# Preparing the queries of batches 4 to 7 earlier within a batch's loop, and moving three small operations from GpSimd to VectorE

### What does this kernel compute?

```python
x = x + tanh(g_ffn[0]) * L0_ffn(layernorm(x))       # 32 experts, the best 8 of each token are summed
q = heads(layernorm(x) @ Wq.T + bq)                 # per batch: 256 tokens, 16 heads of 16
k = heads(ctx @ Wk.T + bk)
v = heads(ctx @ Wv.T + bv)
scores = einsum('bhqd,bhkd->bhqk', q, k) / 4
attn = softmax(where(abs(i - j) <= 64, scores, -inf))
x = x + tanh(g_xattn[1]) * (attn @ v @ Wo.T + bo)   # then the second feed-forward
```

### What was edited?

`early(b)` holds for b = 2 to 5 (PLAIN is 4, B is 8), so for the queries of batches 4 to 7. In these the moments go from step 4 to 1, the shift from 5 to 2, the rows from 5 to 3, the transposition from 6 to 4, its split from 6 to 5, and the projection from behind the loop, after `values(b, par, 4)`, to its step 7. On GpSimd the inverse root comes after two transfers of a batch where six and the bias stood ahead of it. `add_bias`, `keys_lo` and all of `values_lo` but that of batch 1 (and 0) go to VectorE; keys_lo and values_lo of the batches prepared ahead of the loop stay.

```diff
+        def early(b):
+
+            return PLAIN - 2 <= b < B - 2
...
                 if 1 <= b < 5:
-                    add_fetched(b + 3, 3, 5)
-                add_bias(b)
+                    add_fetched(b + 3, 3, 4)
+                if early(b):
+                    inverse_root(7 + b, 2 * b + 4, 2 * b + 6)
...
                 if 1 <= b < 5:
-                    add_fetched(b + 3, 5, 6)
-                if b + 2 < B:
+                    add_fetched(b + 3, 4, 6)
+                if b + 2 < B and not early(b):
                     inverse_root(7 + b, 2 * b + 4, 2 * b + 6)
-                    keys_lo(b + 2)
...
-                if b + 1 < B:
-                    values_lo(b + 1, 1 - par)
                 if b == 0:
+                    values_lo(1, 1)
...
-                    if n == 5 and within(b + 2):
+                    if n == (3 if early(b) else 5) and within(b + 2):
                         query_rows(b + 2)
-                    if n == 6 and within(b + 2):
+                    if n == (5 if early(b) else 6) and within(b + 2):
                         query_turn_hi(b + 2, par)
...
+                    if n == (1 if early(b) else 4) and within(b + 2):
+                        query_moments(b + 2)
                     if n == 4 and within(b + 2):
-                        query_moments(b + 2)
-                    if n == 6 and later(b):
+                        keys_lo(b + 2)
+                    if n == 6 and b and within(b + 1):
+                        values_lo(b + 1, 1 - par)
+                    if n == 0 and later(b):
+                        add_bias(b - 1)
+                    if n == (5 if early(b) else 6) and later(b):
                         add_attention(b - 1)
-                    if n == 5 and within(b + 2):
+                    if n == (2 if early(b) else 5) and within(b + 2):
                         query_shift(b + 2)
-                    if n == 6 and within(b + 2):
+                    if n == (5 if early(b) else 6) and within(b + 2):
                         query_turn_lo(b + 2, par)
...
                 if n == 4:
+                    add_bias(B - 1)
                     add_attention(B - 1)
...
-                    if n == 6 and within(b + 2):
+                    if n == (4 if early(b) else 6) and within(b + 2):
                         query_turn(b + 2)
+                    if n == 7 and early(b):
+                        project_queries(b + 2, par)
...
-                if within(b + 2):
+                if within(b + 2) and not early(b):
                     project_queries(b + 2, par)
```

More of the change, by code:

```diff
@@ L716, in values_lo @@
                                         V2[par][:, :, 0:DH], ALU.subtract).then_inc(v_ready, 1)
[L718 to L723, removed]
             def rows2_lo(n):
@@ L1655, in context_lo, with add_bias, keys_lo, values_lo @@
                                         ALU.subtract).then_inc(c_split, 1)
+            def add_bias(b):
+                dve.wait_ge(turns[1].rows_ready, b + 1)
+                xb = X[:, 2 * b:2 * b + 2, :]
+                nc.vector.tensor_tensor(xb, xb, tgb[:, 0, :].unsqueeze(1).broadcast_to([P, 2, D]), ALU.add)\
+                    .then_inc(bias_added, 1)
+            def keys_lo(b):
+                dve.wait_ge(kh_done, b + 1)
+                nc.vector.tensor_tensor(kl[b % 3], tk, kh[b % 3], ALU.subtract).then_inc(k_ready, 1)
+            def values_lo(b, par):
+                dve.wait_ge(v_hi_done, b + 1)
+                nc.vector.tensor_tensor(V2[par][:, :, HV:HV + DH], vt.rearrange("p (n d) -> p n d", d=DH),
+                                        V2[par][:, :, 0:DH], ALU.subtract).then_inc(v_ready, 1)
             def add_attention(b):
```

### What does the profiler show before the change?

The page is one execution under the profiler, slowest core; times in us unless marked ns, Lnnn a source line. Parts: engine busy times, 40 slices in busy tenths (PEclk is TensorE's granted clock), DMA queues, the critical chain, the costliest instruction groups (busy, mean ns, idle before and its releaser), DMA issues.

```text
span 1019.6 us, 22425 instructions
## 1 busy us (share of the span) xinstructions
PE 777.5 (76%) x7596; PEld 566.6 (56%) x7597; DVE 725.6 (71%) x1881; ACT 488.5 (48%) x772; POOL 544.4 (53%) x486
## 2 busy tenths in 40 slices
PE   4268288888888888424788787885886889999995
PEld 4134166777767776312355454553453466678884
DVE  6995886766766666656786866867668667757774
ACT  4577755555555555422554454553634622224332
POOL 4768517565675654278588578874203312306631
PEclk9578559999999999765797796796867799999998
DMA  7165406586565658473324244341000001112210
GB/s 270 40 214 158 132 13 194 171 260 171 155 185 174 175 170 123 136 246 105 117 74 67 33 59 58 48 57 27 2 2 32 32 1 43 63 47 82 82 53 22
DMA packets 59087, 104.29 MB, mean 102 GB/s; under 512 B 10176, under 2 KB 40896, under 8 KB 58880
## 3 DMA queue, kind: packets, MB, share of 16 engines
q0 software_dynamic: 22560, 47.47, 20.8%
q1 hardware_dynamic: 36448, 55.79, 16.6%
HBM read 73.34 MB, written 29.88 MB: 101 GB/s over the span
## 4 chain that ended last, share of the span: by engine, by line
PE 49%; DVE 19%; POOL 10%; issue 8%; DMA 8%; ACT 5%; SPq 0%; POOLq 0%; DVEq 0%; ACTq 0%
PE ps L2020 12%; PE ps L2021 12%; PE ps L2022 11%; DMA X<-y_rows,slot_of 4%; POOL HT L689 3%; PE ps L2146 3%; PE ps L2171 2%; POOL X L699 2%; PE ps L2314 2%; DVE X L1713 2%; PE ps L2282 1%; DVE nm L1649 1%; DMA qa<-h_rows,decs 1%; DVE shift L1731 1%; PE ps L2304 1%
## 5 line engine op out<-in xcount | busy, mean ns | idle before, releaser
L676 POOL DMA_INDIRECT HT<-h_rows,decs x120 | 116.0, 967 | 99.5 <-DVE tops L1566 43.7
L699 POOL DMA_INDIRECT X<-y_rows,slot_of x64 | 105.0, 1640 | 28.0 <-DMA X<-y_rows,slot_of 20.7
L975 ACT ACTIVATE stage<-ps 128x1024 f16<-128x1024 f16 x80 | 81.8, 1023 | 59.2 <-PE ps L2146 58.8
L689 POOL DMA_INDIRECT HT<-y_rows,slot_of x64 | 68.6, 1071 | 47.6 <-DMA y_rows<-HT 27.4
L1649 DVE TENSOR_REDUCE nm<-ps 128x4 f32<-128x768 f32 x64 | 61.0, 954 | 42.7 <-PE ps L2287 42.5
L1540 DVE SCALAR_TENSOR_TENSOR prod<-ps,act_s 128x256 f32<-128x256 f32 x80 | 34.0, 425 | 79.5 <-ACT act_s L981 79.5
L2020 PE MATMUL ps<-big,stage 128*128 x320 | 88.0, 275 | 0.3 <-ACT stage L975 0.3
L2021 PE MATMUL ps<-big,stage 128*128 x320 | 88.0, 275 | 0.0
L2022 PE MATMUL ps<-big,stage 128*128 x320 | 88.0, 275 | 0.0
L1086 ACT ACTIVATE TM<-ps 128x768 f32<-128x768 f32 x64 | 51.7, 807 | 75.1 <-PE ps L2314 74.3
L2020 PE MATMUL ps<-big,H_hi 128*128 (+1 forms) x272 | 74.2, 273 | 4.7 <-DVE H_lo L1850 3.2
(11 more groups left out here) (421 smaller groups left out, 2586.0 us busy)
## 6 DMA issues: line engine op xcount, KB each, us to landing
y_rows<-HT SPq DMA_DIRECT2D x80, 256.0 KB, 2.5
ew_raw<-in_wexp SPq DMA_DIRECT2D x14, 384.0 KB, 3.3
qa<-in_wexp SPq DMA_DIRECT2D x13, 384.0 KB, 3.4
TM<-in_wrest SPq DMA_DIRECT2D x9, 480.0 KB, 4.2
pc_raw<-in_wexp SPq DMA_DIRECT2D x7, 384.0 KB, 3.7
ew_raw<-in_wrest SPq DMA_DIRECT2D x5, 480.0 KB, 3.7
TM<-in_ctx SPq DMA_DIRECT2D x4, 512.0 KB, 8.2
X<-in_x SPq DMA_DIRECT2D x4, 512.0 KB, 8.9
```

The source lines that it names most:

```text
L676: nc.gpsimd.indirect_dma_start(out=G[s % BODY][:, HROW * j:HROW * j + HROW].bitcast(I32), out_offset=None, in_=h_rows, in_offset=bass.Indi ...
L689: nc.gpsimd.indirect_dma_start(out=Z[:, (g // 2) * TOP_K + k, :], out_offset=None, in_=y_rows, in_offset=bass.IndirectOffsetOnAxis(ap=slot ...
L699: nc.gpsimd.indirect_dma_start(out=X[:, t, :], out_offset=None, in_=y_rows, in_offset=bass.IndirectOffsetOnAxis(ap=slot_of[:, t * TOP_K + ...
L975: nc.scalar.activation(gT[:, q % 2, :], ps16[q % 2], ACT.Copy).then_inc(gt_done, 1)
```

### How fast was the old version?

| what | value |
|---|---|
| median of 3 runs | 1020.5 us (1017.26 to 1022.78) |
| profiled execution | 1021.29 us, span 1019.6 us |
| busy: PE, DVE, ACT, POOL | 76%, 71%, 48%, 53% of the span |
| granted TensorE clock, 610 to 620 us and 650 to 660 us | 0.52 and 0.57 of full |
| granted TensorE clock, 640 to 650 us | 1.00 of full |
| POOL busy of 230 us, from 500 to 730 us | 154.97 us |
| bias, L722, on POOL | 1848 ns median, x8 |
| keys' lower part, L711, on POOL | 2182 ns median, x6 |
| values' lower part, L715, on POOL | 1156 and 1202 ns median, x4 each |

### Faster or slower?

Faster: a run takes 2.7% less time than it did.

| | before | after |
|---|---|---|
| median of 4 runs | 1020.15 us (1017.26 to 1022.78) | 992.35 us (991.75 to 993.39) |
| ratio | | 0.9729, 95% interval 0.9701 to 0.9757 |
| span of the profiled execution | 1019.6 us | 990.0 us |

In the kernel after, lines of `attend` have other numbers: the maxima L1649 are L1645, the shift L1731 is L1745, the probabilities' lower part L1689 is L1703, the split of the queries L1634 is L1630, score rows L2282 and L2287 are L2303 and L2308, score columns L2314 are L2335, the transposition L2039 is L2060, the adding transfers L699 are L703.

What follows compares the result with a forecast made beforehand. GpSimd's transfers and VectorE's tail were taken to hold batches 2 to 5 at about 36 us, from 40.7: four times 4.7 is 19 us, with perhaps 1 lost in batches 0 and 1; 17 to 18 off, 1003 us, range 994 to 1014.

Steps and rivals of the forecast that it cites:

- GpSimd's pace: Batches 2 to 5: 16 transfers at 2.07 us (33 us) and a root of about 1 let GpSimd keep 34 to 35 us.
- A batch at 36 us, four times 4.7 us saved: Batches 2 to 5 go from 40.7 to about 36 us each, held by GpSimd's transfers and VectorE's tail: 19 us saved.
- VectorE's tail: VectorE's work behind a batch's last maxima, said to hold the batch at about 36 us together with GpSimd's transfers.
- the 1.9 us a batch: TensorE's wait for the split queries, about 1.9 us; with the earlier projection the split no longer holds up the next score rows.
- the clock: TensorE's clock, said to be granted at about half after its stall for the normalised rows.
- 1 us lost in batches 0 and 1: In batches 0 and 1, where VectorE is nearly full, the added work costs perhaps 1 us.
- one such row: The two-column shift on VectorE, 3.19 us while GpSimd works on the keys, should fall to a few tenths of a microsecond.
- the moved work as about even: VectorE gains about 2.7 us of work a batch and gets most of it back from stretched operations.
- The way to the other side: In-order VectorE waits at steps 1 and 2 for late transfers or root, 5 us a batch: 1026 us; slower had chance 0.04.

### Why was the prediction wrong?

The prediction had 1003 us, 994 to 1014; the kernel took 992.35. The direction was right, and so was the transfer queue as what held the longest batches before; how short a batch gets without that hold was not, and the sum was too small: 17 to 18 us forecast, 27.8 measured.

**The main cause of the measured time** is that three sums left GpSimd, whose queue of adding transfers decided when the next queries were ready. With that part of the change alone the kernel took 1000.95 us, 18.7 less than the kernel before beside it (15.5 by the ratio of the runs). The rest is the projection of the queries ahead of the batch's last values: with only that added to the moved sums, 992.16 us (985.48 to 998.28), the time of the full change. Moments, shift, rows and transposition at earlier steps add nothing that could be measured to those two; without the early projection the full change took 997.0 us. The shares depend on the order: the earlier steps alone, with the sums left on GpSimd, already gave 16.3 us.

**GpSimd's pace: nearly right, and partly by luck.** The prediction said that 16 transfers of 2.07 us and a root of about 1 us allow a batch each 34 to 35 us. After the change two late roots lie 35.3 us apart. But 2.07 is a miscount: between the starts at 652.59 and 681.57 lie 13 transfers after the first, not 14, which is 2.23 us each, with one long wait among them:

```profile
671.44 1.55 POOL L699 DMA_INDIRECT X<-y_rows,slot_of  x1 [0.34 <-DMA X<-y_rows,slot_of]
675.24 1.55 POOL L699 DMA_INDIRECT X<-y_rows,slot_of  x1 [2.25 <-DMA X<-y_rows,slot_of]
```

In the kernel after, 15 steps from transfer to transfer between the two roots (633.94 to 666.71) take 2.18 us each, and the step with the root in it, from 666.71 to 669.19, 2.48, so a root adds 0.3 us and not 1. A transfer priced too low and a root priced too high came out even.

**A batch at 36 us, four times 4.7 us saved: the step that failed most.** Batches are counted here from 0, and batch 3 is the pass that attends it. Batches 2 to 5 took 40.1 us each before (160.5 in all; 40.7 was read from three shifts) and 33.9 after: 24.9 us saved in place of 19, the largest part of the miss. The transfer queue was taken as the bound of all four, and 1 to 2 us were put on top for VectorE's tail. But the queue holds VectorE only where its root comes late, in batches 3 and 4; in batch 2 the root was not late, and in batch 5 no transfers are left. There a batch is as short as VectorE, ScalarE and TensorE make it: 31.7 us in batch 3, whose root was only 2.4 us late, and 32.2 in batch 5, against 37.7 and 38.7 before. The early projection took part in making that floor: from the copy of a batch's maxima to the first maxima of the next one went by in 5.4 us, with a late one in 8.6. The prediction named this effect, with the 1.9 us a batch that TensorE waited for the split queries before, and left it out of the sum; it measured 3.2. It did the same with the clock, which it had seen granted at about half after TensorE's stalls: the average over batches 2 to 5 rose from 0.80 to 0.90 of full, and the sum had no term for it. What the clock gave by itself stays open.

**1 us lost in batches 0 and 1: wrong in sign.** They were 2.7 us shorter, and 5.4 and 5.1 in the two kernels that have the same code in these batches and unread work on GpSimd only later. VectorE got 2.6 us a batch of new work, but its shift no longer waits out GpSimd's sums (3.19 and 2.08 us before in these two, 0.15 after), nor does it in any other batch. Over the stretch of the attention, from 500 to 790 us, the VectorE instructions that took at least 0.25 us longer than the shortest of their line and shape summed up to about 28 us of excess before and about 5 after. The prediction saw one such row and the moved work as about even; the excess was larger than the work, and VectorE's busy time fell by 12.9 us with 20 instructions more. That sums on GpSimd are what stretches them was tried: beside unread sums put on GpSimd a subtraction took 3.10 us, beside fills of nearly the same length (5.57 us against 6.22) 0.95. The Trainium skill, "GPSIMD Engine Reference", Elementwise — side-by-side cycle accounting, has GpSimd take 1.96 times as long as VectorE for a sum of two f32 inputs of 2048 elements; here the keys took 2.18 us there and 1.22 on VectorE, 1.8 times.

**Batch 6 and what follows: left out of the sum.** Batch 6 got 3.6 us shorter. Batch 7's queries were projected before it began, so the stretch at its head, from the copy of the maxima to the first new maxima, fell from 8.2 to 5.8 us, which is 2.4 of them. The part behind batch 6 got 2.2 shorter.

**The way to the other side: its mechanism was there, its price was not.** VectorE does stand still at step 2 for the root, 2.4 us in batch 3 and 4.6 in batch 4; 7 us in all, where the prediction's unlikely case had 5 a batch. The prediction held it unlikely because the transfers land before that step. They did, but the root stands in the same queue behind two transfers of the next batch, and these made it late. With the sums left on GpSimd and the steps early it waited 2.9, 7.5 and 3.8 us, and the kernel still took 1003.38 us, 16.3 less than before.

**What stays open.** With the sums left on GpSimd, how much of the 16.3 us is the early projection and how much the early root was not tried. The first 500 us, in which no moved instruction runs, took 3.8 us longer in the profiled execution after, and 3.4 to 8.5 us longer in those of the six experiments, which ran on other chips; the cause stays open.

### What carries over to other kernels?

A queue that paces a loop binds only in those passes in which it is late. Read each pass by itself, ask what the floor is once the queue has slack, and use that floor for the others. An in-order engine at the end of a pass is worth feeding early: the cheapest part of this change, one projection issued before work that waits for another engine, was worth as much as all of the steps moved with it, as far as the runs can tell. And count intervals, not rows, when a price is read from a timeline. When sums sit on GpSimd beside a busy VectorE, count the stretched instructions on VectorE as part of their price.

### What did the runs show of the hardware?

- A VectorE operation of two columns with both inputs in SBUF took 0.15 us alone and up to 3.19 us while GpSimd ran two sums in a row; one of 768 columns 0.95 and 3.10. Beside fills on GpSimd that operation took 0.95, and the operations around it that read PSUM took 0.96 and 0.75 us beside fills, 0.96 and 0.74 beside sums.
- TensorE's granted clock, averaged over batches 2 to 5, was 0.80 of full in the kernel before and 0.90 in the kernel after. The same code of batch 1 took 41.2 us at 0.75 and 38.6 us at 0.81.
- An adding gather issued by GpSimd held it 1.55 us and landed after 3.8 (medians, the kernel before); a plain gather of the same rows held it 0.96 us and landed after 2.8. Two chains of adds in turn came to 2.23 us a transfer in the kernel before, with one wait of 2.25 us among 13, and to 2.18 in the kernel after, with waits of 0.2 to 0.9 us.
- Five fills of 128x1024 f16 took GpSimd 5.6 us, 1.1 each.
